# Gate weights computed one step later, one input load put ahead of a weight load, and three attention projections in other PSUM banks

## What was changed

- The gate's weights of a pair are computed on VectorE one step later, in the odd step, after the heads' scaling and ahead of the row sums; from step 30 on they stay where they were.
- The second half of the first expert's weights is asked for in step 5 in place of step 4, so one input load is issued ahead of it.
- The projections of tiles 0 and 1 go to PSUM bank 0 and that of tile 2 to bank 1 (others stay in bank 7). The scores of the next three steps no longer wait for VectorE's read of bank 7; waits for the new banks are added.
- In the ramp GpSimd waits for VectorE's scaling of the tokenizer's rows (`y_scale` of the step's first tile) before it makes the input's remainder (`split_x`); VectorE scales those rows ahead of the heads; ScalarE copies the heads' sums (`inv_T`) ahead of rounding the input.

```diff
@@ -102,6 +102,10 @@
 
 def y_bank(t):
     return 3 if t >= 2 * FAST else 7 if t in (1, 3, 5) else 1 if t == 2 * FAST - 1 else 0
+
+
+def at_bank(n):
+    return 0 if n < FAST - 5 else 1 if n == FAST - 5 else 7
 
 
 def h_bank(gi):
@@ -260,7 +264,6 @@
         ps_wkvd = psum[:, 6, 0:KD * LAT].rearrange("p (a b) -> p a b", a=KD)
         ps_oT = psum[:, 7, 0:KD * P].rearrange("p (m c) -> p m c", m=KD)
         ps_inv = psum[:, 6, 0:KD * P].rearrange("p (m c) -> p m c", m=KD)
-        ps_at = psum[:, 7, 0:D]
 
 
         ld_wd = [sem(f"ld_wd{k}") for k in range(KF)]
@@ -345,6 +348,9 @@
         def x2_half(n6):
             return slice(PC * (n6 // 2 % 2) + ROWS * (n6 % 2), PC * (n6 // 2 % 2) + ROWS * (n6 % 2 + 1))
 
+        def ps_at(n):
+            return psum[:, at_bank(n), 0:D]
+
         def x2_of(n):
 
             e, pair, c = SEQ[n]
@@ -422,7 +428,7 @@
                 for p in range(3, PAIRS):
                     if x_step(p - 1) == s:
                         load_x(p)
-                if s == 4:
+                if s == 5:
                     sp.wait_ge(we0_lo_ok, PARTS // 2)
                     sp.dma_start(we_raw0, w12[0, :, WCOLS:]).then_inc(ld_we0, 16)
                 p = (s - 7) // 2
@@ -547,6 +553,8 @@
                 if y0 is not None:
                     y_norm(y0)
                 if ramp:
+                    if y0 is not None:
+                        pool.wait_ge(h0_ok, y0 + 1)
                     split_x(next_x(s))
                 if not ramp:
                     hidden_lo(turned[0])
@@ -696,6 +704,13 @@
                 act.wait_ge(xn_turned, p + 1)
                 nc.scalar.activation(xnT_hi[:, :, :].rearrange("p k (b t) -> p k b t", t=S),
                                      ps_xnT.rearrange("p k j (b t) -> p k (j b) t", b=2)[:, :, :, 0:S], ACT.Copy).then_inc(xnT_hi_ok, 1)
+
+            def copy_sums(n5):
+                if not tile_in(n5):
+                    return
+                act.wait_ge(inv_turned, n5 + 1)
+                after(act, oT_ok, n5)
+                nc.scalar.activation(inv_T[:, :, :], ps_inv, ACT.Copy).then_inc(inv_T_ok, 1)
 
             def step(s):
                 n3, n4, n5, n6 = s - 3, s - 4, s - 5, s - 6
@@ -734,16 +749,15 @@
                     nc.scalar.activation(q_sb[:, :, :, 0:S], ps_qk.rearrange("p m (b t) -> p m b t", t=S), ACT.Copy).then_inc(q_ok, 1)
                 if ramp:
                     round_rows(turn_pair(s))
+                    copy_sums(n5)
                 split_x(next_x(s))
                 if s == 0:
                     act.wait_ge(ld_first, 16)
                 if s == 0 or not ramp:
                     hidden(turned[0])
                 ffn_hidden(ub)
-                if tile_in(n5):
-                    act.wait_ge(inv_turned, n5 + 1)
-                    after(act, oT_ok, n5)
-                    nc.scalar.activation(inv_T[:, :, :], ps_inv, ACT.Copy).then_inc(inv_T_ok, 1)
+                if not ramp:
+                    copy_sums(n5)
                 if tile_in(n4):
                     act.wait_ge(shift_ok, n4 + 1)
                     nc.scalar.activation(probs[:, n4 % 2, :, 0:S], probs[:, n4 % 2, :, 0:S], ACT.Exp).then_inc(probs_ok, 1)
@@ -994,8 +1008,8 @@
                     if s != 4:
                         y_center(y0)
                     rows_lo(turn_pair(s))
+                    y_scale(y0)
                     scale_heads(n5)
-                    y_scale(y0)
                     if s < 4:
                         y_center(y1)
                         y_scale(y1)
@@ -1010,6 +1024,8 @@
                 ffn_lo(ub)
                 if s > FAST:
                     scale_heads(n5)
+                if gate_pair(s - 1) is not None and s < DENSE:
+                    gate_weights(gate_pair(s - 1))
                 if tile_in(n4):
                     dve.wait_ge(probs_ok, n4 + 1)
                     nc.vector.tensor_reduce(row_sum[:, :], probs[:, n4 % 2, :, 0:S], AX.X, ALU.add).then_inc(sum_ok, 1)
@@ -1028,7 +1044,7 @@
                 y_center(ym)
                 if tile_in(n5):
                     dve.wait_ge(at_sum, n5 + 1)
-                    nc.vector.tensor_tensor(tile_rows(n5), ps_at, tile_rows(n5), ALU.add).then_inc(h1_ok, 1)
+                    nc.vector.tensor_tensor(tile_rows(n5), ps_at(n5), tile_rows(n5), ALU.add).then_inc(h1_ok, 1)
                     dve.wait_ge(h1_ok, n5 + 1)
                     nc.vector.bn_stats(h1_stats[:, :], tile_rows(n5)).then_inc(h1_st_ok, 1)
                     dve.wait_ge(h1_st_ok, n5 + 1)
@@ -1051,7 +1067,7 @@
                     nc.vector.tensor_scalar(xn2[:, :], tile_rows(n5), h1_mv[:, 0:1], h1_rstd[:, 0:1],
                                             ALU.subtract, ALU.mult).then_inc(xn2_ok, 1)
                 ffn_lo(uc)
-                if gate_pair(s) is not None:
+                if gate_pair(s) is not None and s >= DENSE:
                     gate_weights(gate_pair(s))
                 ffn_lo(ud)
 
@@ -1108,6 +1124,8 @@
                 after(pe, y_cent, t - 1 if t < 7 or y_bank(t) == 1 else t)
                 if y_bank(t) in (1, 3):
                     pe.wait_ge(h_ok, min(hs, KF * FAST) if y_bank(t) == 1 else hs)
+                if y_bank(t) == 0:
+                    after(pe, h1_ok, (t // 2 + 1) - 5)
                 if t == 0:
                     pe.wait_ge(wp_lo_ok, 2)
                     pe.wait_ge(bias_ok, 1)
@@ -1126,6 +1144,7 @@
                 after(pe, f_lo_ok, f_before(i) + 1)
                 if i == 0:
                     pe.wait_ge(y_cent, 2 * FAST - 1)
+                    pe.wait_ge(h1_ok, FAST - 5)
                 if f == 0:
                     if not pair:
                         pe.wait_ge(x2_back[(n - PAIR_SEQ) % 2], 32 * ((n - PAIR_SEQ) // 2 + 1))
@@ -1155,6 +1174,7 @@
                 pe.wait_ge(f_lo_ok, i + 1)
                 if i == 0:
                     pe.wait_ge(y_cent, 2 * FAST)
+                    pe.wait_ge(h1_ok, FAST - 4)
                 if f == 0:
                     after(pe, y_added, TILES_BY[n - 1 if n > PAIR_SEQ + 1 else min(n, PAIR_SEQ)])
                     if n == 0:
@@ -1177,10 +1197,12 @@
                 if not tile_in(n5):
                     return
                 pe.wait_ge(oT_lo_ok, n5 + 1)
+                if at_bank(n5) != 7:
+                    pe.wait_ge(y_cent, y_before(n5 + 6))
                 if n5 == 0:
                     pe.wait_ge(wo_lo_ok, 1)
                 for k in range(KD):
-                    last = split_product(ps_at, oT_hi[:, k, :], oT_lo[:, k, :], wo_hi[:, k, :], wo_lo[:, k, :], k == 0, k == KD - 1)
+                    last = split_product(ps_at(n5), oT_hi[:, k, :], oT_lo[:, k, :], wo_hi[:, k, :], wo_lo[:, k, :], k == 0, k == KD - 1)
                 last.then_inc(at_sum, 1)
 
             def turn_sums(n5, n3, n6):
@@ -1234,7 +1256,8 @@
                     pe.wait_ge(k_exp_ok, n4 // 2 + 1)
                     after(pe, pT_ok, n5)
                     after(pe, v_ok, min(n3, TILES))
-                    after(pe, h1_ok, n5)
+                    if at_bank(n5 - 1) == 7:
+                        after(pe, h1_ok, n5)
                     pe.wait_ge(y_cent, min(2 * (s - 1), 6))
                     for m in range(KD):
                         for clip in range(2):
```

## What the kernel has to compute

```python
pair = jnp.concatenate([x[:, 0::2, :], x[:, 1::2, :]], axis=-1)
h = jnp.tanh(jnp.einsum('btf,gf->btg', pair, Wd) + bd)
h = layernorm(jnp.einsum('btg,dg->btd', h, Wp) + bp, gamma, beta)
...
q = x @ Wq; latent_kv = (x @ Wk + x @ Wv) @ W_down_kv     # x = layernorm(h)
k_rec = latent_kv @ W_up_k; v_rec = latent_kv @ W_up_v
scores = clip(qh @ kh.T * scale) * decay; attn = softmax(scores)
h = h + (attn @ vh) @ Wo
...
u = sigmoid(x @ Wu + bu)                                   # x = layernorm(h)
k = clip(ceil(u * 4), 1, 4)
y = relu(x @ W1[e] + b1[e]) @ W2[e] + b2[e]                # for every expert e
for i in range(1, 5):                                      # expert (s + i - 1) % 4 for row s
    out = out + where(k >= i, u / i, 0) * y[expert]
h = h + out
```

## Baseline

| what | value |
|---|---|
| time, median of 3 | 1104.63 us (1102.9 to 1105.99) |
| the profiled execution's own time | 1101.85 us |
| span of the profiled execution | 1100.0 us |
| PE (TensorE matmul) busy | 1048.0 us, 95% |
| DVE (VectorE) busy | 649.9 us, 59% |
| ACT (ScalarE) busy | 608.0 us, 55% |
| POOL (GpSimd) busy | 291.2 us, 26% |
| mean granted TensorE clock | 0.994 |

### Profiler output for the unedited kernel

One profiled execution on the slowest core, in us unless ns is written; L12 is line 12 of the kernel. 1 busy time (PEld: TensorE's weight loads), 2 busy tenths in 40 slices (PEclk: granted clock), 3 DMA queues, 4 the chain that ended last, 5 costly groups with the idle time before them and its releaser, 6 DMA issues.

```text
span 1100.0 us, 23416 instructions
## 1 busy us (share of the span) xinstructions
PE 1048.0 (95%) x9468; PEld 983.1 (89%) x9468; DVE 649.9 (59%) x1313; ACT 608.0 (55%) x1272; POOL 291.2 (26%) x352
## 2 busy tenths in 40 slices
PE   8888799999999998799999999999999999999997
PEld 8877799999999987789999999999999999999997
DVE  4677777777878787786654323336555654344333
ACT  5655677666667656676654554444444444444443
POOL 4776554545554434432210010100000000000000
PEclk9999999999999999999999999999999999999999
DMA  6111001111100004002112111231111111223111
GB/s 220 58 58 57 20 21 39 38 39 39 38 21 20 20 20 153 20 21 97 38 39 71 42 38 38 70 120 38 38 49 63 38 38 38 56 67 101 56 57 38
DMA packets 29518, 58.58 MB, mean 53 GB/s; under 512 B 3426, under 2 KB 19812, under 8 KB 28388
## 3 DMA queue, kind: packets, MB, share of 16 engines
q1 hardware_dynamic: 29412, 57.08, 16.0%
HBM read 44.88 MB, written 12.19 MB: 52 GB/s over the span
## 4 chain that ended last, share of the span: by engine, by line
PE 76%; DVE 12%; POOL 6%; issue 2%; DMA 2%; ACT 1%; SPq 0%; DVEq 0%; ACTq 0%
PE psum L1081 24%; PE psum L1082 23%; PE psum L1083 23%; PE psum L1269 2%; DVE fh_lo L856 2%; DMA x_raw<-in_xT_dram 2%; POOL h_rstd L578 1%; PE psum L1304 1%; DVE w_step L887 1%; DVE probs L991 1%; DVE resid L917 1%; DVE h_stats L1033 1%; DVE resid L1031 1%; PE psum L1316 1%; DVE row_max L986 1%
## 5 line engine op out<-in xcount | busy, mean ns | idle before, releaser
L856 DVE TENSOR_TENSOR fh_lo<-psum,fh_hi 128x496 fp32r<-128x496 f32 x256 | 172.3, 673 | 333.3 <-ACT fh_hi L658 332.8
L1081 PE MATMUL psum<-we_hi,fh_hi 128*128 128x256 f32 x1024 | 289.3, 282 | 3.6 <-DVE fh_lo L856 3.5
L1083 PE MATMUL psum<-we_hi,fh_lo 128*128 128x256 f32 x1024 | 288.1, 281 | 0.0
L1082 PE MATMUL psum<-we_lo,fh_hi 128*128 128x256 f32 x1024 | 288.1, 281 | 0.0
L1081 PE MATMUL psum<-x_hi,we_hi 128*128 128x248 f32 (+1 forms) x688 | 232.2, 337 | 18.1 <-DVE fh_lo L856 18.1
L654 ACT ACTIVATE psum<-psum,b1T 128x496 f32<-128x496 f32 x168 | 108.9, 648 | 245.9 <-PE psum L1083 245.9
L1082 PE MATMUL psum<-x_lo,we_hi 128*128 128x248 f32 (+1 forms) x688 | 228.8, 333 | 0.0
L1083 PE MATMUL psum<-x_hi,we_lo 128*128 128x248 f32 (+1 forms) x688 | 228.2, 332 | 0.0
L1081 PEld LDWEIGHTS psum<-we_hi,fh_hi 128*128 128x128 f32 x1024 | 193.5, 189 | 12.0 <-DVE fh_lo L856 4.8
L1082 PEld LDWEIGHTS psum<-we_lo,fh_hi 128*128 128x128 f32 x1024 | 193.3, 189 | 6.0
L1083 PEld LDWEIGHTS psum<-we_hi,fh_lo 128*128 128x128 f32 x1024 | 193.8, 189 | 0.0
(11 more groups left out here) (145 smaller groups left out, 1810.5 us busy)
## 6 DMA issues: line engine op xcount, KB each, us to landing
x_hi<-x_spill SPq DMA_DIRECT2D x21, 496.0 KB, 3.6
x_lo<-x_spill SPq DMA_DIRECT2D x21, 496.0 KB, 4.5
x_raw<-in_xT_dram SPq DMA_DIRECT2D x15, 496.0 KB, 3.3
we_raw<-in_w_dram SPq DMA_DIRECT2D x6, 1024.0 KB, 7.7
x_spill<-x_hi SPq DMA_DIRECT2D x16, 248.0 KB, 2.5
x_spill<-x_lo SPq DMA_DIRECT2D x16, 248.0 KB, 2.6
out_dram<-resid SPq DMA_DIRECT2D x16, 192.0 KB
resid<-in_w_dram SPq DMA_DIRECT2D x2, 1024.0 KB, 6.3
```

Source lines behind the costliest of these rows:

```text
L856: nc.vector.tensor_tensor(fh_lo[:, i % SLOTS, :, 0:S], ps_f_clips(i), fh_hi[:, i % SLOTS, :, 0:S].bitcast(F32), ALU.subtract).then_inc(f_l ...
L1081: nc.tensor.matmul(dst, lhs_hi, rhs_hi, start=first, stop=False)
L1082: nc.tensor.matmul(dst, lhs_hi, rhs_lo, start=False, stop=False)
L1083: return nc.tensor.matmul(dst, lhs_lo, rhs_hi, start=False, stop=last)
```

## Expected

PE was taken to set the pace in the sparse steps, waiting mainly for the remainder VectorE reads from bank 0. Gains of 9 + 2.5 + 1 + 1 = 13.5 us gave 1091 us, 1084 to 1098 in 8 of 10 cases.

## Measured

Faster: a run takes 1.2% less time than it did.

| kernel | median us | lowest to highest | ratio to before, 95% interval |
|---|---|---|---|
| before | 1105.24 | 1102.9 to 1105.99 | |
| after | 1092.99 | 1091.57 to 1094.16 | 0.9884 (0.9869 to 0.99) |

The change makes the kernel 12.25 us faster. The profiled execution of after took 1093.37 us, with a span of 1091.5 us and a mean granted clock of 0.990. The two spans differ by only 8.5 us; the last experiment shows why.

What follows compares the result with a forecast made beforehand.

Steps and rivals of the forecast that it cites:

- a net 9 us from the gate's move: Sparse steps: some 13 us of PE's waits go in even steps, 4 us come back; net gain 9 us.
- 2.5 us from the earlier load and copy: Step 5: ScalarE's 2.66 us idle and PE's 2.56 us wait for the heads' sums; some 2.5 us come back.
- 1 us from the order of scaling and splitting: Ramp: the rows' 1.95 us scaling becomes short, GpSimd's 2.3 us split starts later; 1 us for four steps.
- 1 us from the freed banks: Ramp: PE may start three scores earlier, but VectorE's clipping stands behind its norm anyway; 1 us.
- The 4 us that were to come back: Odd sparse steps: up to 1 us a step stays as delay; 4 us taken back for the sparse steps.
- 13 us of waits for the remainder: Even sparse steps: 1.88 us moved exceeds the 1.27 us mean wait, so eleven steps' waits nearly go, some 13 us.
- the slack behind them: Odd sparse steps: slack guessed at half a microsecond, against up to 1 us a step that stays.
- the rival: Odd steps: full 1.88 us delay beyond slack in all eleven, later split starves tokenizer; about 1109 us; slower overall 0.04.
- The ramp's terms, 4.5 us: Ramp: 2.5 us from earlier load and copy, 1 us from scaling before splitting, 1 us from freed banks.

Runs made afterwards that it cites:

- the last experiment: The kernel before, unchanged, run once more for another trace: 1106.36 us measured once, span 1104.5 us, clock 0.990.

## Review

### Why the prediction was right, and where its terms were off

The forecast was 1091 us, 13.5 us faster, from four terms: a net 9 us from the gate's move, 2.5 us from the earlier load and copy, 1 us from the order of scaling and splitting, 1 us from the freed banks. The kernel measured 1092.99 us, 12.25 us faster (0.9884, 0.9869 to 0.99).

**The main cause is the gate's move.** Moved alone it takes the kernel from 1106.55 to 1094.83 us, a ratio of 0.9891 (0.9878 to 0.9904): nearly the whole gain. Left out, with the rest of the change in place, it costs 8.1 us (1101.13 us against 1092.99). In the even ones of the sparse steps, 8 to 29 of the kernel's pipeline, VectorE computed the gate's weights, 1.9 us of tiny operations, just ahead of the feed-forward remainder, the operation that reads PSUM bank 0 empty and frees it for PE's next matmul, and PE waited for that. From 160 to 385 us the kernel before had (total us, times, longest us):

```profile
PE psum L1081 <- DVE fh_lo L856: 6.8, 7, 1.1
```

In after, and with the gate moved alone, that stretch shows no such wait. From step 10 to step 24, seven pairs of steps, the kernel before took 223.4 us in the first trace, the one read before the change, and 222.8 in a second one, and after 216.4, so 0.9 to 1.0 us a pair came back, the whole mean wait.

**The 4 us that were to come back came by another path.** The net 9 us were 13 us of waits for the remainder that go from the even steps, less 4 us that return as the same wait in the odd steps. The first part was about right: over the stretch that the 13 us were read from, these waits were 16.5 us before (15.0 in the second trace) and are 3.9 us after, so 11 to 13 us went. The return is the step of the sum that failed. Up to step 24 PE never waits for the remainder of an odd step: VectorE's idle times of 0.30 and 0.59 us and the slack behind them, which I had guessed at half a microsecond, were enough. So the rival, that the gate's operations delay this remainder in all odd steps (1109 us), fell with it. What came back stands in two of the last odd steps, as waits for the expanded keys of 5.1 us in all, which the kernel before did not have. There the gate's operations hold VectorE for 2.95 us (419.61 to 422.56 us in after) ahead of the row sums, and the key expansion comes later. That 5.1 is near 4 is luck. All in all the gate's move alone took PE's idle time (span less busy time) from 51.2 us in the second trace to 40.9, 10.3 us where 9 were forecast.

**The last three of the eleven even steps gave little in time.** From step 24 to 31 after takes 109.9 us, the gate's move alone 108.4, before 109.3 and 109.8. PE's idle time there fell from 14.1 and 14.8 to 12.7 us in after, but the granted clock is lower in that stretch (mean 0.94 against 0.97; one fall, at 395 us, stands in no other trace), and PE's busy time rose from 95.1 and 95.0 to 97.2 us. With the gates of these steps back in the even steps the waits for the keys go and the remainder's grow from 4.0 to 7.9 us; PE is idle for 15.4 us and busy for 95.0, and the kernel is no faster (1091.94 us, 0.9894 against 0.9884). In after's trace the clock took what the waits gave; that the move brings the fall is not shown.

**The clock hid part of the gain.** Twelve microseconds from the gate are more than the 6.4 us of steps 10 to 24. The first trace was one of the kernel's rarer executions, with a mean clock of 0.994. The second (1106.36 us) has a clock of 0.990, as after's has, and against it the account closes: 2.3 us up to step 8, 4.4 us from step 8 to 10, 6.4 us from 10 to 24, and -0.1 us from 24 to 31, together 13.0, the difference of the spans (1104.5 - 1091.5). Of these 13.0 us, 12.4 are idle time of PE (51.2 to 38.8 us) and 0.6 busy time. Against the first trace 13.2 us of idle time went, and 4.7 us of longer busy time (1048.0 to 1052.7 us) covered part of it.

From step 8 to step 10 the second trace takes 35.33 us, the first one 30.96, and after 30.90. The clock drops to its lower level twice there in the second trace, the second time right after PE's 2.2 us wait for the remainder at the end of step 8. With the gate moved that wait is 0.39 us and the second fall is gone, so of the 4.4 us some 1.9 are the wait and 2.6 shorter busy time (33.1 to 30.5 us). Of the five traces taken with the gate in the even steps, four show a fall between 130 and 145 us; of the three with the gate moved, none does. But the first trace has the same 2.2 us wait and no fall behind it, and from step 24 to 31 after's busy time is 2.2 us longer than the second trace's. That the gate's move pays by sparing falls of the clock, beyond the waits, is not shown.

The Trainium skill's page "TensorE: Matmul & The Clock Gate", section "What's actually happening", says that an activity monitor sets the array's clock by how busy the engine has lately been; the second trace agrees, with windows of 5 us at a mean clock of 0.51 and 0.66 behind stretches in which PE was busy for 2.53 and 2.75 of 5 us. That such a stretch brings a fall in one execution and none in another (2.19 of 5 us busy at 115 us in the first trace, clock 1.00 after it) is shown here and not explained.

**The ramp's terms, 4.5 us, came to some 2.3 us.** After starts step 8 2.3 us earlier than the second trace of before and 2.0 us earlier than the first. All of the change but the gate takes PE's idle time from 51.2 to 48.7 us; it gives 1101.13 us (0.9961, 0.9946 to 0.9976), 4.3 us faster by the ratio, but in its trace the busy time is lower as well (1050.8 us against 1053.3, clock 0.992). The earlier load does what was said: put in alone it gives 0.9966 (0.9954 to 0.9979), and PE's 2.6 us wait in step 5 goes. The order of scaling and splitting alone gives 0.9985 (0.9972 to 0.9999), about the 1 us forecast, though not in four steps: mainly in step 5, where the scaling had stood behind a wait for the heads' sums. Each alone starts step 6 1.5 to 2.1 us earlier, and all together 2.1 us: their gains in that step overlap, and the forecast added them. The freed banks were not run alone, so their 1 us is open; with the load alone PE waited 3.4 us for the read of bank 7, a wait that the trace of after no longer has there.

So the gate's term was too small and the ramp's too large, and the sum, 13.5 us against 12.25, came nearer than its parts since the two errors partly cancel. In PE's idle time the two halves add up: 10.3 and 2.5 us, together 12.4. In the measured times they do not (0.9891 times 0.9961 is 0.9852, measured 0.9884); how far the clock explains that was not followed.

### What to carry to other kernels

Small operations that nobody waits for at once should not stand in front of the one that frees a shared buffer: look at what an engine does just before the releaser of the bottleneck's wait, and move it to a step where the bottleneck has slack. Look also for what the moved operations will stand in front of there: late in these steps they put off another chain, and 5.1 us of waits came back. Before two traces are subtracted, compare their mean clocks with those of the timed runs; a trace of an unusually good execution of the old kernel hides part of the gain (8.5 us between the spans here, 12.25 us between the medians). Where the clocks differ, compare the idle time of the bottleneck engine.

### What was not expected of the hardware

- Executions of one unchanged kernel differ in their mean clock, and their times with it. In the 19 timed runs of before on one chip, the three with a mean clock of 0.993 or more took 1100.8 to 1101.3 us, the sixteen with 0.988 to 0.991 took 1104.9 to 1109.2 us.
- VectorE's scaling of 128x256 numbers (0.48 us in after, where GpSimd's subtraction waits for it) took 2.54 us when it started 0.06 us after GpSimd's 2.33 us subtraction, and ended 0.27 us behind it, as if it had not begun before (timeline of the kernel with the load alone):

```profile
74.39 2.33 POOL L495 TENSOR_TENSOR x_lo<-x_raw,x_hi 128x992 fp32r<-128x992 f32 x1
74.45 2.54 DVE L917 SCALAR_TENSOR_TENSOR resid<-resid,y_rstd,beta_b 128x256 f32<-128x256 f32 x1
```

The Trainium skill's page "SBUF — State Buffer", section "Terms", says that these two engines share a pair of ports, held by one for a whole instruction while the other is blocked. The rows agree.
